# Half-array transposes, scaling after the value product, and relative logits on four quarter tiles

## The chip, the cores and the metric

The kernel runs on one core of a Trainium2 chip. The metric is device time in microseconds, from the program's start to its end, as the median of several runs. The engines are PE (TensorE: matmuls and transposes, with PEld for the loading of its weights), DVE (VectorE), ACT (ScalarE), POOL (GpSimd) and SP (SyncE, which here issues every DMA).

## The reference

All data are float32. The input x has 8 images of 256 channels, 64x64 pixels. One layer follows:

```python
x = x + conv(_ln_c(x), wq, wkv, height_rel, width_rel, w_out, b_out)   # halo attention
t = _to_tokens(x)
t = t + ffn(_ln_t(t), U_*, V_*, b_*)                                    # recurrence over 4096 tokens
# inside conv: 8 heads of 32 channels; each 8x8 block of queries sees a window of 14x14 keys
attn = einsum('bnqd,bnkd->bnqk', q * SCALE, k) + _pos_bias(q, height_rel, width_rel)
attn = softmax(where(mask, min, attn))
out = einsum('bnqk,bnkd->bnqd', attn, v)        # then w_out and b_out
```

The position bias is a sum of two relative logits: q times a table of 27 height vectors and q times a table of 27 width vectors, each gathered by the distance of key and query. Keys outside the image are masked.

## The kernel before

The attention stage goes over 64 rows of blocks (8 images x 8 rows; a row is 8 blocks of 8x8 pixels, 512 pixels). The recurrence stage comes after it, steps through the tokens in 16 chunks that run side by side, and is not touched by the change.

A row is cut into eight slots, u = 0 to 7: two blocks (a duo) times one group of four heads (g). For one slot PE computes scores (L562): eight matmuls on four 64x64 tiles of the array, queries by 196 keys. The relative logits are folded into the contraction: of the 64 channels of a head pair's tile, 32 hold q and 32 hold relative logits, against a one-hot pattern on the side of the keys. DVE takes the negative maximum (`largest`, L991), ACT four exponentials with their sums (`weigh`, L848), DVE the reciprocal of the sums (`invert_sums`, L997), POOL divides the probabilities by the sums (`divide_probs`, L1241). Two slots later PE transposes the probabilities (`turn_probs`, L572): eight transposes, each of 128 queries by 98 keys. ACT and DVE copy them out of PSUM (`keep_turned`, L855 and L1002), and PE multiplies them with the values (`weigh_values`, L590, four tiles of 32 columns). DVE copies the result of a duo to SBUF (`keep_result`, L1007).

Between these, each slot has a share of the work for other rows, written out by hand in `first_part` and `last_part`: the projections of keys, values, queries for the row after next (L492, L513), of the output for the row before (L492), the means, variances and spread factors of two layer norms (L441, L446, L453), and the relative logits of the next row. These are made by `relate` (L538, L542), twice a row: once for the four even blocks and once for the odd ones. Its weights hold four heads on the diagonal, 128 channels by 128 logits, and each matmul takes 128 channels to 64 logits, in two column halves of the array. All logits of one call lie in one PSUM bank, MISC_A, and DVE adds the mask and puts them into the query tiles (`place_relative`, L982, four pieces a call).

The order on each engine is the order of the code. Engines wait for each other through semaphores that count up. A bank of PSUM is one buffer: the score banks are written again only when the exponentials before are done, the bank O_BANK only when the result of the duo before is kept. Key and value windows, queries and x are double buffered by row. SP goes through one fixed list a row: it stores keys, waits for their landing, loads the next row's key windows in four DMAs, stores values, waits for their landing, loads value windows in 16 DMAs, then moves residual, sums and norms.

In the trace each float32 matmul of the program is two records, a transpose is one.

## Time and profile before

| | |
|---|---|
| time, median of 3 runs (range) | 4363.6 us (4363.17 to 4368.56) |
| profiled execution, its own time | 4365.6 us, span of its instructions 4363.9 us |
| granted TensorE clock, mean over the span | 0.993 of 2.4 GHz |
| busy: PE, PEld | 4289.0 us (98%), 3383.7 us (78%) |
| busy: ACT, DVE, POOL | 2666.2 us (61%), 2391.4 us (55%), 1792.8 us (41%) |
| attention stage, recurrence stage | from 0 to about 2737 us, from there to the end |

How to read it: the page gives the busy time of an engine and its share of the span, then groups of instructions by line. Matmuls are pipelined, so the time of a record is longer than its share of PE; what a record costs is read from the start of one to the start of the next. "Idle before" is the time in which an engine had nothing to do ahead of an instruction, and the name behind the arrow is what ended that time. Where a line of the timeline has no such bracket, the engine went on without a pause that the profile shows.

### The profile page before, as it was taken

The page shows a single profiled execution, that of the slowest core. Times are in us where ns is not written, and L with a number is a line of the kernel's source. Part 1 is how long each engine was busy: PE and PEld are TensorE (multiplying, and loading weights), DVE is VectorE, ACT ScalarE, POOL GpSimd, SP SyncE. Part 2 cuts the span into 40 slices and gives each one's busy share as a digit, 9 for nine tenths or more (in the row PEclk, how much of TensorE's full clock was granted, in tenths as well). Part 3 has the DMA queues.
Part 4 walks back from the last instruction along what each step waited for, and adds up shares of the span by engine and source line. Part 5 has one row for each costly group of instructions (what it writes and reads, how often), then busy time and mean ns, then how long its engine had stood idle before and what let it go on. Part 6 is the DMA issues. An engine that isn't in the chain of part 4 may idle for free. (4 is left out here: it accounts for less than half of the span.)

```text
span 4363.9 us, 137536 instructions
## 1 busy us (share of the span) xinstructions
PE 4289.0 (98%) x52160; PEld 3383.7 (78%) x52160; DVE 2391.4 (55%) x4057; ACT 2666.2 (61%) x7799; POOL 1792.8 (41%) x1165
## 2 busy tenths in 40 slices
PE   7999999999999999999999998999999999999998
PEld 5667766777667667776676775899999999999997
DVE  4666666666666666666666665333333333333333
ACT  4777777777777777777777775344444444444443
POOL 3555555555555555555555554101222222222221
PEclk9999999999999999999999999999999999999999
DMA  5455555555555555555555554401022022022000
GB/s 162 125 140 133 144 138 136 140 135 139 142 133 145 131 143 142 134 140 142 132 146 134 139 132 135 137 0 77 0 115 115 0 115 115 0 115 87 28 38 39
DMA packets 737115, 485.24 MB, mean 111 GB/s; under 512 B 548842, under 2 KB 682730, under 8 KB 733036
## 3 DMA queue, kind: packets, MB, share of 16 engines
q1 hardware_dynamic: 736748, 479.46, 39.8%
q8 instruction: 339, 5.55, 0.5%
q14 instruction: 28, 0.23, 0.0%
HBM read 310.79 MB, written 168.57 MB: 110 GB/s over the span
## 5 line engine op out<-in xcount | busy, mean ns | idle before, releaser
L848 ACT ACTIVATE arena<-ps,arena 128x196 f32<-128x196 f32 x2048 | 840.0, 422 | 728.0 <-PE ps L572 541.6
L1241 POOL TENSOR_TENSOR arena<-arena 128x784 f32<-128x784 f32 x512 | 764.3, 1493 | 1213.4 <-DVE arena L997 1210.6
L916 ACT ACTIVATE arena<-ps,gate_bias 128x128 f32<-128x128 f32 x1824 | 569.2, 363 | 869.5 <-PE ps L761 869.5
L761 PEld LDWEIGHTS ps<-arena 128*128 128x128 f32 x7296 | 862.6, 192 | 17.7 <-DVE arena L1144 1.8
L761 PE MATMUL ps<-arena 128*128 128x128 f32 x7296 | 864.0, 275 | 1.9 <-DVE arena L1144 1.6
L752 PE MATMUL ps<-arena 128*128 128x256 f32 x3648 | 840.6, 381 | 4.0 <-issue 4.0
L752 PEld LDWEIGHTS ps<-arena 128*128 128x128 f32 x3648 | 673.3, 191 | 82.4 <-issue 4.3
L991 DVE TENSOR_REDUCE arena<-ps 128x4 f32<-128x784 f32 x512 | 499.1, 975 | 434.5 <-PE ps L562 429.4
L492 PE MATMUL ps<-arena 128*128 128x512 f32 x1536 | 726.3, 603 | 2.0 <-DVE arena L965 1.4
L838 ACT ACTIVATE arena<-arena 32x512 f32<-32x512 f32 x512 | 582.2, 1137 | 9.7
L1136 DVE TENSOR_TENSOR arena<-arena 128x256 f32<-128x256 f32 x304 | 129.4, 426 | 836.5 <-ACT arena L916 836.5
L572 PE MATMUL ps<-arena 128*98 128x128 f32 x4096 | 557.2, 279 | 4.6 <-POOL arena L1241 4.1
L1301 POOL TENSOR_TENSOR arena<-arena 128x1024 f32<-128x1024 f32 x64 | 189.8, 2966 | 874.6 <-DVE arena L1144 874.6
L562 PEld LDWEIGHTS ps<-arena 64*64 64x64 f32 x8192 | 264.2, 132 | 269.3 <-issue 247.7
L562 PE MATMUL ps<-arena 64*64 64x196 f32 x8192 | 458.8, 339 | 11.9 <-ACT arena L848 11.9
L492 PEld LDWEIGHTS ps<-arena 128*128 128x128 f32 x1536 | 275.0, 193 | 251.2 <-issue 248.9
L572 PEld LDWEIGHTS ps<-arena 128*98 128x98 f32 x4096 | 428.0, 128 | 53.5 <-POOL arena L1241 6.6
L848 ACT ACTIVATION_READ_ACCUMULATOR arena<-ps,arena 128x1 f32 x2048 | 416.2, 203 | 0.0
L1002 DVE COPY arena<-ps 98x512 f32<-98x512 f32 x512 | 352.9, 689 | 112.1 <-PE ps L572 108.2
L982 DVE TENSOR_TENSOR arena<-ps,arena 32x512 f32<-32x512 f32 x512 | 352.0, 687 | 60.4 <-PE ps L542 46.3
L590 PEld LDWEIGHTS ps<-arena 98*32 98x32 f32 x16384 | 253.2, 110 | 153.4 <-issue 147.2
L590 PE MATMUL ps<-arena 98*32 98x64 f32 x16384 | 336.0, 223 | 7.1 <-DMA arena<-v_scratch 4.3
(70 smaller groups left out, 4230.6 us busy)
## 6 DMA issues: line engine op xcount, KB each, us to landing
arena<-v_scratch SPq DMA_DIRECT2D x1024, 98.0 KB
arena<-in_x SPq DMA_DIRECT2D x128, 512.0 KB, 4.3
arena<-k_scratch SPq DMA_DIRECT2D x256, 225.5 KB
arena<-tn_scratch SPq DMA_DIRECT2D x9, 4096.0 KB, 21.4
k_scratch<-arena SPq DMA_DIRECT2D x64, 512.0 KB, 3.7
v_scratch<-arena SPq DMA_DIRECT2D x64, 512.0 KB, 5.0
t_scratch<-arena SPq DMA_DIRECT2D x256, 128.0 KB, 4.4
tn_scratch<-arena SPq DMA_DIRECT2D x256, 128.0 KB, 3.2
```

The lines of the kernel that those rows point to most:

```text
L492: last = mm(ps[:, bank, :], w[:, kt, m * P:(m + 1) * P], rhs(kt), start=(kt == 0), stop=(kt == G - 1))
L562: last = mm(ps[Q * par:Q * par + Q, S_BANK + hl, 256 * a:256 * a + KEYS], q_a[n[1] % 2][dims, pair, i, Q * hl:Q * hl + Q], keys_of(k_line[ ...
L572: last = nc.tensor.transpose(ps[0:KH, PT_BANK + kh, P * s:P * s + P], probs[u % BUFS][:, s, KH * kh:KH * kh + KH], ident)
L590: last = mm(ps[D * j:D * j + D, O_BANK, lo:lo + Q], v_t[n[1] % 2][0:KH, 2 * duo + par, kh, D * h:D * h + D], p_t[u % 2][0:KH, kh, slot, Q ...
L752: mm(dst[:, m], w_u[:, k, kt, P * m:P * m + P], src[:, kt], start=(m == 0 and kt == 0), stop=False, skip_group_check=True)
L761: last = mm(ps[:, 3 * (r // 2 % 2) + k, lo:lo + COLS], w_h[:, k, kt, P * m:P * m + P], prev[:, kt, :], start=False, stop=(m == G - 1 and k ...
L838: copy(dst.rearrange("p (x o) q -> p o x q", o=2), q_b[n[1] % 2][lo:lo + D, g, :].rearrange("p (o q x) -> p o x q", q=Q, o=2), ACT.Copy)\
L848: last = copy(probs[u % BUFS][:, s, :], ps[:, S_BANK + s // 2, 256 * (s % 2):256 * (s % 2) + KEYS], ACT.Exp, bias=nmx[u % BUFS][:, s:s + 1 ...
L916: last = nc.scalar.activation(gate[k][:, COLS * m:COLS * m + COLS], ps[:, 3 * (r // 2 % 2) + k, COLS * (G * (r % 2) + m):COLS * (G * (r % ...
L991: nc.vector.tensor_reduce(nmx[u % BUFS], s, AX_X, ALU.max, negate=True).then_inc(mx_ready, 1)
L1002: cp(p_t[u % 2][0:KH, 1].rearrange("p l q -> p (l q)"), ps[0:KH, PT_BANK + 1, :]).then_inc(pt1_evac, 1)
L1241: nc.gpsimd.tensor_tensor(probs[u % BUFS], probs[u % BUFS], rc[u % BUFS].unsqueeze(2).to_broadcast([P, HPG, KEYS]), ALU.mult)\
```

## The change

1. **Scaling behind the value product.** POOL no longer divides the probabilities. It spreads the four reciprocals of a slot over 32 columns each (`spread_inverses`, a copy to 128x128). PE transposes that tile into the other half of O_BANK (`spread_sums`), ACT copies it to SBUF for each duo (`keep_wide`), and DVE multiplies the value product by it where it copied before (`keep_result`). `turn_probs` waits for the exponentials alone.
2. **Row-tiled transposes.** The probabilities are transposed in sixteen pieces of 64 queries by 98 keys, alternately from the upper and the lower 64 partitions, into two different banks. A bank then holds one block of the duo.
3. **Relative logits as four 64x64 tiles.** The tables keep their two diagonal halves alone (`own_half`). `relate` runs once a row: channels 0 to 63 and 64 to 127, even and odd blocks, make four tiles; the two channel halves write to two banks, MISC_A and STAT_BANK.
4. **Other work dealt out anew.** Key, value, query and output projections use the banks MISC_B and MISC_A in turn and are spread over the slots in halves (`slots`); means, spreads, `place_relative`, `centre`, `scale`, `residual` and POOL's squares stand in other slots; xn has two buffers.

SP's list is not changed.

```diff
             def turn_probs(n, u):
-                pe.wait_ge(pn_ready, count(n, UNITS, u + 1))
+                wait_alone(pe, p_ready, count(n, UNITS, u + 1))
+                await_alone(pe, pt0_evac, count(n, UNITS, u))
+                await_alone(pe, pt1_evac, count(n, UNITS, u))
                 for kh in range(2):
-                    await_(pe, (pt0_evac, pt1_evac)[kh], count(n, UNITS, u))
                     for s in range(HPG):
-                        last = nc.tensor.transpose(ps[0:KH, PT_BANK + kh, P * s:P * s + P],
-                                                   probs[u % BUFS][:, s, KH * kh:KH * kh + KH], ident)
-                    last.then_inc(pt_ready, 1)
+                        for par in range(2):
+                            rows = slice(Q * par, Q * par + Q)
+                            lo = Q * (HPG * kh + s)
+                            last = nc.tensor.transpose(ps[0:KH, PT_BANK + par, lo:lo + Q],
+                                                       probs[u % BUFS][rows, s, KH * kh:KH * kh + KH], ident[rows, rows])
+                            if kh == 1 and s == HPG - 1:
+                                last.then_inc(pt_ready, 1)
+
+            def spread_sums(n, u):
+
+                duo, g = divmod(u, G)
+                pe.wait_ge(rc_spread, count(n, UNITS, u + 1))
+                if g == 0:
+                    await_(pe, o_evac, count(n, DUOS, duo))
+                nc.tensor.transpose(ps[:, O_BANK, G * P + P * g:G * P + P * g + P], rcs[u % BUFS], ident).then_inc(rc_wide, 1)
...
+            def relate(n):
+
+                pe.wait_ge(q_evac, count(n, 2, 2))
+                await_(pe, xn_ready, count(n, 1, 2), ROWS)
+                await_(pe, tn_ready, count(n, 1, -3))
                 qv = q_b[n[1] % 2].rearrange("p g (o r c x) -> p g o r c x", o=2, r=BLK, c=BLK)
-                rv = ps[:, MISC_A, :].rearrange("p (g r c x) -> p g r c x", g=G, r=BLK, c=BLK)
-                halves = (slice(0, P // 2), slice(P // 2, P))
+                tiles = [(slice(Q * pair, Q * pair + Q), slice(Q * odd, Q * odd + Q), odd,
+                          ps[:, (MISC_A, STAT_BANK)[pair], :].rearrange("p (g r c x) -> p g r c x", g=G, r=BLK, c=BLK))
+                         for pair, odd in ((0, 0), (1, 1), (0, 1), (1, 0))]
                 for y in range(BLK):
-                    for cols in halves:
-                        mm(rv[cols, :, y, :, :], rely[:, y, cols], qv[:, :, odd, y, :, :], start=(y == 0), stop=False,
+                    for dims, to, odd, rv in tiles:
+                        mm(rv[to, :, y, :, :], rely[dims, y, :], qv[dims, :, odd, y, :, :], start=(y == 0), stop=False,
                            skip_group_check=True)
...
+            def keys(n, m, kts=both):
...
+                        await_(pe, r_evac, count(n, HEADS, -(HEADS // 2)))
...
             def mean1(n):
...
-                await_(pe, tn_ready, count(n, 1, -5))
+                await_(pe, r_evac, count(n, HEADS, -HEADS))
...
+            def keep_wide(n, duo):
+
+                await_(act, o_evac, count(n, DUOS, duo))
+                act.wait_ge(rc_wide, count(n, UNITS, G * duo + G))
+                act.wait_ge(o_ready, count(n, UNITS, G * duo + G))
+                copy(wide, ps[:, O_BANK, G * P:2 * G * P], ACT.Copy).then_inc(wide_kept, 1)
...
             def keep_result(n, duo):
                 await_(dve, y_ready, count(n, 2, -2))
+                dve.wait_ge(wide_kept, count(n, DUOS, duo + 1))
                 dve.wait_ge(o_ready, count(n, UNITS, G * duo + G))
-                cp(o_b[n[1] % 2][:, :, P * duo:P * duo + P], ps[:, O_BANK, 0:G * P].rearrange("p (g q) -> p g q", g=G))\
-                    .then_inc(o_evac, 1)
...
+                tt(o_b[n[1] % 2][:, :, P * duo:P * duo + P], ps[:, O_BANK, 0:G * P].rearrange("p (g q) -> p g q", g=G),
+                   wide.rearrange("p (g q) -> p g q", g=G), ALU.mult).then_inc(o_evac, 1)
...
-            def divide_probs(n, u):
-                pool.wait_ge(rc_ready, count(n, UNITS, u + 1))
-                nc.gpsimd.tensor_tensor(probs[u % BUFS], probs[u % BUFS],
-                                        rc[u % BUFS].unsqueeze(2).to_broadcast([P, HPG, KEYS]), ALU.mult)\
-                    .then_inc(pn_ready, 1)
+            def spread_inverses(n, u):
+
+                await_alone(pool, rc_wide, count(n, UNITS, u - 3))
+                wait_alone(pool, rc_ready, count(n, UNITS, u + 1))
+                nc.gpsimd.tensor_copy(rcs[u % BUFS].rearrange("p (j d) -> p j d", d=D),
+                                      rc[u % BUFS].unsqueeze(2).to_broadcast([P, HPG, D])).then_inc(rc_spread, 1)
...
              def step(n):
...
                     if exists(ahead):
                         if u == 2:
                             keep_keys(ahead, 1)
-                        if u == 6:
-                            keep_queries(ahead, 0)
+                        if u in (3, 4):
+                            keep_values(ahead, u - 3)
                     if exists(after):
                         place_queries(after, u)
...
-                        if u in (2, 3):
-                            keep_values(ahead, u - 2)
-                        if u == 6:
-                            keep_queries(ahead, 1)
+                        if u in (6, 7):
+                            keep_queries(ahead, u - 6)
+                    if u == 1 and exists(before):
+                        keep_wide(before, DUOS - 1)
+                    if u in (3, 5, 7):
+                        keep_wide(n, (u - 3) // 2)
                     weigh(n, u)
```

PE in slots 0 and 1 of a row, before. L572 is the turning of the probabilities, L453 a spread factor, L538 and L542 a relate, L562 scores, L590 the value product, L441 a mean and L492 a projection.

```order
L572 MATMUL ps<-arena 98x128 x8
L453 MATMUL ps<-arena 128x128 x4
L538 MATMUL ps<-arena 64x2x32 x16
L542 MATMUL ps<-arena 64x16x4 x16
L562 MATMUL ps<-arena 64x196 x8
L590 MATMUL ps<-arena 32x64 x16
L572 MATMUL ps<-arena 98x128 x8
L441 MATMUL ps<-arena 128x512
L492 MATMUL ps<-arena 128x512 x2
L562 MATMUL ps<-arena 64x196 x8
```

The relate of slot 0 has half of the row's blocks; a second one of the same form stands in slot 4. The key projection of slot 1 is one half of the keys (two matmuls).

The same two slots now. L583 is the turning, L545 and L549 the relate, L594 the transpose of the spread reciprocals (`spread_sums`), L569 scores, L610 the value product, L498 a projection.

```order
L583 MATMUL ps<-arena 98x64 x16
L545 MATMUL ps<-arena 64x2x32 x32
L549 MATMUL ps<-arena 64x16x4 x32
L594 MATMUL ps<-arena 128x128
L569 MATMUL ps<-arena 64x196 x8
L610 MATMUL ps<-arena 32x64 x16
L583 MATMUL ps<-arena 98x64 x16
L498 MATMUL ps<-arena 128x512 x3
L594 MATMUL ps<-arena 128x128
L569 MATMUL ps<-arena 64x196 x8
```

The whole relate stands in slot 0, the spread factor has gone to slot 7 and the mean to slot 2. Slot 1 has three matmuls of the key projection, and a single 128x128 transpose stands ahead of every slot's scores.

DVE in slots 1 and 2, before: L982 are pieces of relative logits, L1002 the copy of turned probabilities, L997 the reciprocal, L991 the maximum, L1007 the copy of a result, L943 the centring of the first norm.

```order
L982 TENSOR_TENSOR arena<-ps,arena 32x2x4x64
L1002 COPY arena<-ps 98x512
L997 RECIPROCAL arena<-arena 128x4
L982 TENSOR_TENSOR arena<-ps,arena 32x2x4x64 x3
L991 TENSOR_REDUCE arena<-ps 128x4
L1007 COPY arena<-ps 128x2x128
L1002 COPY arena<-ps 98x512
L997 RECIPROCAL arena<-arena 128x4
L943 TENSOR_TENSOR arena<-arena,ps 128x1024
L991 TENSOR_REDUCE arena<-ps 128x4
```

Now, from the piece that ends slot 0: L1027 are the pieces, L1036 the maximum, L1048 the copy, L1042 the reciprocal, L1054 the scaled result.

```order
L1027 TENSOR_TENSOR arena<-ps,arena 32x2x4x64
L1036 TENSOR_REDUCE arena<-ps 128x4
L1027 TENSOR_TENSOR arena<-ps,arena 32x2x4x64 x3
L1048 COPY arena<-ps 98x512
L1042 RECIPROCAL arena<-arena 128x2x2
L1027 TENSOR_TENSOR arena<-ps,arena 32x2x4x64
L1036 TENSOR_REDUCE arena<-ps 128x4
L1027 TENSOR_TENSOR arena<-ps,arena 32x2x4x64 x3
L1054 TENSOR_TENSOR arena<-ps,arena 128x2x128
L1048 COPY arena<-ps 98x512
L1042 RECIPROCAL arena<-arena 128x2x2
```

Three pieces now stand directly behind the maximum of slot 0 and three behind that of slot 1, and the centring of the first norm has left slot 2.

## Rows read from the trace of the kernel before

**Rows 1.** Stretches: us; busy by engine and records; PE clock, DMA share, GB/s

```profile
500.00:2400.00 1900.00, 1900.00 (x29429) 1327.75 (x29426) 1271.70 (x2014) 1369.19 (x4021) 1030.98 (x730) 1.00 0.56 138
2737.00:4345.00 1608.00, 1605.45 (x10944) 1511.50 (x10944) 594.90 (x1219) 742.23 (x2162) 345.91 (x139) 1.00 0.15 63
```

**Rows 2.** PE in time, one row: start us, us, line, shape, records

```profile
1515.95 1.08 PE L572 MATMUL ps<-arena 128*98 128x128 f32 x8
1516.87 0.60 PE L453 MATMUL ps<-arena 128*128 128x128 f32 x4
1517.40 1.15 PE L538 MATMUL ps<-arena 128*64 128x64 f32 x32
...
1519.41 0.89 PE L562 MATMUL ps<-arena 64*64 64x196 f32 x16
1520.24 0.65 PE L590 MATMUL ps<-arena 98*32 98x64 f32 x32
1520.82 1.08 PE L572 MATMUL ps<-arena 128*98 128x128 f32 x8
1521.74 1.02 PE L441 MATMUL ps<-arena 128*128 128x512 f32 x2
1522.60 1.88 PE L492 MATMUL ps<-arena 128*128 128x512 f32 x4
1524.41 0.89 PE L562 MATMUL ps<-arena 64*64 64x196 f32 x16
...
1547.97 3.60 PE L492 MATMUL ps<-arena 128*128 128x512 f32 x8
1551.50 0.90 PE L562 MATMUL ps<-arena 64*64 64x196 f32 x16
...
1557.48 0.75 PE L572 MATMUL ps<-arena 128*98 128x128 f32 x5
```

**Rows 3.** PE's weight loads in time, two short windows of that row

```profile
1519.41 0.15 PEld L562 LDWEIGHTS ps<-arena 64*64 64x64 f32 x4
...
1520.82 0.18 PEld L572 LDWEIGHTS ps<-arena 128*98 128x98 f32 x2
```

**Rows 4.** The page's groups: busy us, mean ns of one, idle before

```profile
L1241 POOL TENSOR_TENSOR arena<-arena 128x784 f32<-128x784 f32 x512 | 764.3, 1493 | 1213.4 <-DVE arena L997 1210.6
...
L562 PEld LDWEIGHTS ps<-arena 64*64 64x64 f32 x8192 | 264.2, 132 | 269.3 <-issue 247.7
...
L492 PEld LDWEIGHTS ps<-arena 128*128 128x128 f32 x1536 | 275.0, 193 | 251.2 <-issue 248.9
L572 PEld LDWEIGHTS ps<-arena 128*98 128x98 f32 x4096 | 428.0, 128 | 53.5 <-POOL arena L1241 6.6
...
L982 DVE TENSOR_TENSOR arena<-ps,arena 32x512 f32<-32x512 f32 x512 | 352.0, 687 | 60.4 <-PE ps L542 46.3
```

**Rows 5.** All engines in time, last row, from scores to scores

```profile
2680.28 0.89 PE L562 MATMUL ps<-arena 64*64 64x196 f32 x16 [1.21 <-ACT arena L848]
...
2681.24 0.97 DVE L991 TENSOR_REDUCE arena<-ps 128x4 f32<-128x784 f32 x1 [0.89 <-PE ps L562]
...
2682.24 0.42 ACT L848 ACTIVATE arena<-ps,arena 128x196 f32<-128x196 f32 x1 [1.62 <-DVE arena L991]
...
2684.12 0.40 PE L562 MATMUL ps<-arena 64*64 64x196 f32 x4 [1.07 <-ACT arena L848]
```

**Rows 6.** SP's waits, 500 to 2500 us: us in total, times, longest

```profile
SPq L235 <- DMA v_scratch<-arena: 224.0, 49, 5.9
SPq L235 <- DMA k_scratch<-arena: 148.2, 48, 4.6
SPq L235 <- DVE arena L970: 100.8, 46, 4.4
SPq L235 <- ACT arena L811: 26.8, 33, 1.8
```

**Rows 7.** DVE groups by line, 1000 to 2000 us

```profile
L1007 DVE COPY arena<-ps 128x256 f32<-128x256 f32 x96 | 39.8, 415 | 0.0
```

More of the change, by code:

```diff
@@ L617, in weigh_next, with slots @@
                     weigh_values(row(n, -1), u + UNITS - 2)
-            def first_part(n):
-                before, past, late = row(n, -1), row(n, -2), row(n, -3)
-                after, ahead, far = row(n, 1), row(n, 2), row(n, 3)
+            def slots(n):
+                before, past, after, ahead, far = row(n, -1), row(n, -2), row(n, 1), row(n, 2), row(n, 3)
                 turn_next(n, 0)
-                if exists(late):
-                    spread2(late)
                 if exists(after):
-                    relate(after, 0)
+                    relate(after)
+                spread_next(n, 0)
                 scores(n, 0)
@@ L654, in first_part @@
                 turn_next(n, 4)
-                if exists(after):
-                    relate(after, 1)
+                if exists(ahead):
+                    values(ahead, 1, range(1, 2))
+                if exists(before):
+                    output(before, 0)
+                spread_next(n, 4)
                 scores(n, 4)
@@ L902, in _ @@
             end = (0, ROWS - 1)
[L903 to L904 removed]
+            keep_turned(end, UNITS - 2)
+            keep_turned(end, UNITS - 1)
+            keep_wide(end, DUOS - 1)
             act.wait_ge(consts, 16 * 10)
```

255 lines of the change are left out of this document (129 added, 126 removed).

## The prediction

> **What bounds the kernel now.** I read the busy time by stretch first [rows 1]. The program has two stages. The attention stage lasts until about 2737 us, the recurrence fills the rest, and the change touches only the first. From 500 to 2400 us PE is busy 1900.00 of 1900 us at a granted clock of 1.00, that is 2.4 GHz, while ACT stands at 72%, DVE at 67% and POOL at 54%. Since a busy PE can hide waits between its instructions, I then read PE in order of time over one row of blocks [rows 2]. No line carries an idle time with a releaser, and one row later the same instruction starts 41.53 us after the first (1515.95 to 1557.48). So in the steady part PE waits for nobody; a row costs what PE's instruction stream costs, and it is priced from start to start.
>
> These prices follow from [rows 2]. Eight records of a projection take 3.53 us to the next scores (1547.97 to 1551.50), four take 1.81 (1522.60 to 1524.41): one record is 0.43, and 0.09 is left over. That 0.09 is the pause when the array goes from full size to small tiles. Four transposes of 128 columns take 0.53 up to a relate, so 0.11 each and the same 0.09. Eight turned probabilities take 0.92 (1520.82 to 1521.74): 8 x 0.11, and 0.04 for the first weight load after a switch, which no matmul covers. Scores take 0.83, the value product 0.58. A relate takes 2.01 for 64 records that run two at a time: less 0.09 and 0.05 for pause and first load, 0.058 for each pair of 64 columns.
>
> Behind PE stands SP, which issues the loads and stores in a fixed order. In 2000 us, 48 rows, it waited 100.8 + 26.8 us for DVE and ACT [rows 6], 2.65 us a row. The other waits are for its own stores to land. So SP needs about 41.5 - 2.65 = 38.9 us a row by itself.
>
> **The change, part by part, per row of eight slots.**
>
> Turned probabilities: eight transposes become sixteen of half the rows and half the columns, in pairs on the upper and lower half of the array. No row shows a transpose in half an array. The nearest is the relate's pair of 64 columns on two tiles, 0.058. Eight pairs and the first load are 0.51 instead of 0.92, so 8 x 0.41 = 3.28 less. Bounds: a pair cannot go under half of 0.11; without any overlap sixteen records of 0.058 cost 0.97, which is 0.4 a row more than before. I take 0.058, because four score tiles on both array halves have their loads issued within 0.15 us although one lasts 0.13 [rows 3, 4], so the halves work at once.
>
> Relate: the same 128 records a row, now four at a time. The value product runs four tiles of 64 columns at (0.58 - 0.11)/8 = 0.059 a group, the pitch of the relate's pairs. So 32 groups cost 1.87 instead of 3.74: 1.87 less, between that and nothing.
>
> Inverse sums turned by PE: eight new transposes of 128 columns, 0.11 each: 0.88 more.
>
> Changes of tile shape: before, a row has 26 (three in a slot, four in the two slots with a relate). After, turned probabilities, full-size work, scores and product each have their own shape: four in a slot, five in slot 0, so 33. Seven pauses of 0.09 make 0.63. The first load after a switch is uncovered too: 0.05 for the small shapes. For 128 columns no row shows it exposed; the load's mean is 193 ns against 132 for 64 columns [rows 4], so I add the difference: 0.11, in five slots. With two spread transposes and one more in slot 0 and one relate fewer that is 0.65, between 0.35 and 0.65. Together 1.28 more.
>
> PE's own work: 41.53 - 3.28 - 1.87 + 0.88 + 1.28 = 38.54 us a row.
>
> New waits. In slots 1 and 2 DVE places three relative pieces behind its maximum. From the start of the scores the maximum is over after 0.96 + 0.97 = 1.93 [rows 5], three pieces of 0.69 [rows 4] end at 4.0, and PE comes to the second key projection, and in slot 2 to the mean, at 0.83 + 0.58 + 0.60 + 0.11 + 4 x 0.43 = 3.84 (in slot 2 two of the four records are four value records of half the columns). With the time of a signal that is 0.25 in each: 0.5, bounds 0 and 1.0. Row: 39.0.
>
> What costs nothing, and its cover. The division on POOL (8 x 1.49, [rows 4]) goes, but no PE instruction of the steady rows waited for it, so its going gains nothing; a copy of 128 elements for 784 takes its place. Scores, maximum, exponentials and the next scores form a loop that in the last row, with little else to do, takes 3.84 us (2680.28 to 2684.12, [rows 5]). The shortest new slots are slot 0 (0.60 + 2.01 + 0.25 + 0.83 + 0.58 = 4.27) and slots 6 and 7 (4.42), so the loop keeps a margin of 0.4. Into it ACT gets four copies a row, each ahead of the exponentials; one of that size took DVE 0.41 [rows 7]. It can start when the product of the slot is over, about 1.55 after the scores began, and ends at 2.0, where exponentials began at 1.96: covered but for some 0.05. Uncovered, the four would cost 4 x 0.41 x 62 = 102 us. The multiplication in place of DVE's copy lies between 0.41 and 0.69 and stands behind a maximum, with time to spare.
>
> The sum: PE asks 39.0, SP 38.9. Both loops depend on each other through double buffers, and SP's landings scatter (longest 5.9 against a mean of 4.6 us, [rows 6]), so neither hides the other's late rows. I take 39.2. Against 41.53 that is 2.33 us, over 62 rows (two at the ends have other limits) 144 us. The profiled execution took 4365.6: 4221. The median of the runs is 2 us lower: 4220. Likeliest range, rows of 38.7 to 39.9: 4185 to 4265.
>
> **A rule of the Trainium skill against the relate.** The value product puts 32 records with their pause into 0.58 us, 0.018 each [rows 2]. The page "TensorE: Matmul & The Clock Gate", section "Wait — 56ns, not 53.3ns?", says that starts never follow closer than about 25 ns, however small the matmul. By that the 128 records of the relates would need 3.2 us instead of 1.87 and the time would be 4302; the trace disagrees wherever tiles alternate, so the measurement decides.
>
> **The rivals.**
> A, slower: transposes on half an array do not overlap, so that both halves pass one after the other. For it: no row shows one, and each row of turned probabilities ran alone on the whole array [rows 2]. Against it: matmuls do overlap across halves [rows 3]. Then a slot's transposes cost 0.97, the row 41.53 + 0.4 - 1.87 + 0.88 + 1.28 = 42.2, and the time 4363.6 + 62 x 0.7 = 4405. The point from which it decides: a pair of 0.106 us makes the row as long as before.
> B, SP or a new wait binds: the second half of the values is now kept one slot later, and SP stores them, waits for the landing and only then issues 16 loads. Any scatter is now without the 2.65 us of reserve. Rows of 40.3: 4363.6 - 62 x 1.2 = 4288, from 4265 to 4325. A loss of the relate's gain alone would land here too.
> C, loads in turn: the second load of 98 columns starts 0.045 after the first (two records end after 0.18 where one lasts about 0.13, [rows 3]). If the two halves load in turn, a pair costs 0.09, a slot 0.76, a row 40.5, with waits 41.0: 4331.
>
> **How the numbers follow.** Likeliest 0.60, B 0.17, C 0.07, A 0.12, and 0.04 for something unnamed on either side. The range from 4180 to 4332 takes in the likeliest, B and C. Less than 0.2% (9 us) cannot be told from no change. Faster: 0.60 + 0.17 + 0.07 + 0.01 = 0.85; slower: A, 0.12; same 0.03.
>
> **What would show it.** Right: PE in time shows sixteen half-size transposes in about 0.5 us from start to next start plus a pause of 0.09, a whole relate in about 2.0, and rows of 39.2; PE waits are small and lie at the key projection of slot 1 and the mean of slot 2; SP's waits for DVE and ACT are nearly gone. Wrong: transposes that take 0.9 (A) or 0.75 (C); PE waiting for loads of v_scratch or k_scratch (B); PE waiting for exponentials before the scores in most slots, which would mean that the copy on ACT is not covered.

## The result and the profile after

The changed kernel takes 4327.0 us (median of 4 runs, 4324.9 to 4335.6) against 4363.9 us; the ratio is 0.992, with an interval from 0.990 to 0.993. It is 37 us faster where 144 were forecast: the direction is right, and three quarters of the gain are missing. The time lies inside the range of 4180 to 4332 only because that range takes in rivals B and C; the likeliest case was 4185 to 4265. The recurrence stage did not change (from the last scores to the end 1657.0 us before, 1657.1 after), so the loss is one of the attention stage.

From here a "row" is measured from the start of one relate to the start of the next, and its mean is taken over the rows of 500 to 2400 us. It was 41.57 us before, was to be 39.2, and is 41.06. Over 62 rows that is 0.51 x 62 = 32 of the 37 us; the rest lies outside that stretch.

The first view is again the busy time of the stretch in the middle of the attention stage, for the kernel after; columns as in [rows 1].

```profile
500.00:2400.00 1900.00, 1824.21 (x33181) 1197.44 (x33176) 1271.83 (x2036) 1446.24 (x4267) 604.46 (x740) 0.99 0.56 140
```

In [rows 1] PE was busy 1900.00 of 1900 us. Now it is idle for 76 us, although it runs more records (33181 instead of 29429). An engine that was the bound has begun to wait. POOL fell from 1030.98 to 604.46 us, as the division went. Which waits PE has, its list of waits over the same stretch says: line, what ended the wait, us in total, times, longest.

```profile
PE ps L549 <- issue: 20.7, 23, 1.7
PE ps L456 <- POOL arena L1275: 13.2, 42, 0.3
PE ps L444 <- DVE arena L1027: 12.2, 46, 0.3
PE ps L610 <- issue: 7.0, 9, 1.4
PE ps L498 <- DVE arena L1027: 6.5, 25, 0.3
PE ps L583 <- issue: 5.3, 7, 1.1
PE ps L545 <- issue: 4.3, 7, 1.1
PE ps L569 <- issue: 1.3, 3, 0.7
```

The kernel before has no entry in this list. There are two families. Three waits for data last 0.3 us each: the mean in slot 2 (L444) and, in 25 of 47 rows, the second key projection in slot 1 (L498) wait for DVE's relative pieces (L1027), and the spread factors in slot 6 (L456) wait for POOL (L1275, `invert2`, the second layer norm). The waits that end by "issue" are another kind: nothing that the profile knows of was missing. They are here called stops. There is about one a row, up to 1.7 us long, and they lie at small tiles: relate (L545, L549), value product (L610), turned probabilities (L583), scores (L569). Lines of full-size work have next to none.

Two rows of PE in order of time show both families (start us, us, engine, line, shape, records, idle before).

```profile
1454.98 1.16 PE L545 MATMUL ps<-arena 64*64 64x64 f32 x64
1455.96 1.20 PE L549 MATMUL ps<-arena 64*64 64x64 f32 x64
1457.10 0.33 PE L594 MATMUL ps<-arena 128*128 128x128 f32 x1
1457.35 0.89 PE L569 MATMUL ps<-arena 64*64 64x196 f32 x16
...
1458.76 0.66 PE L583 MATMUL ps<-arena 64*98 64x64 f32 x16
1459.35 1.98 PE L498 MATMUL ps<-arena 128*128 128x512 f32 x4
1461.60 1.10 PE L498 MATMUL ps<-arena 128*128 128x512 f32 x2 [0.27 <-DVE arena L1027]
1462.53 0.27 PE L594 MATMUL ps<-arena 128*128 128x128 f32 x1
...
1465.69 1.03 PE L524 MATMUL ps<-arena 128*128 128x256 f32 x4
1466.98 1.10 PE L444 MATMUL ps<-arena 128*128 128x512 f32 x2 [0.27 <-DVE arena L1027]
...
1485.05 0.66 PE L583 MATMUL ps<-arena 64*98 64x64 f32 x16
1486.02 0.62 PE L456 MATMUL ps<-arena 128*128 128x128 f32 x4 [0.32 <-POOL arena L1275]
...
1494.21 0.66 PE L583 MATMUL ps<-arena 64*98 64x64 f32 x16
1494.80 1.16 PE L545 MATMUL ps<-arena 64*64 64x64 f32 x64
1495.78 0.99 PE L549 MATMUL ps<-arena 64*64 64x64 f32 x54
1498.26 0.44 PE L549 MATMUL ps<-arena 64*64 64x64 f32 x10 [1.49 <-issue]
...
1536.41 1.16 PE L545 MATMUL ps<-arena 64*64 64x64 f32 x64
```

The first row has no stop: 1454.98 to 1494.80 is 39.82. Against [rows 2], the turned probabilities take 0.59 to the next line instead of 0.92 (1458.76 to 1459.35), the relate's 128 records 2.12 instead of twice 2.01.

The waits are dearer from start to start than the bracket says, since a matmul's drawn end lies behind its share of PE. Four key records take 1.82 to the next record where nothing stops them, here 2.25 (1459.35 to 1461.60). Four value records take 0.86, here 1.29 (1465.69 to 1466.98). A slot's transposes with the spread behind them take 0.59, here 0.97 (1485.05 to 1486.02). That is 0.43, 0.43 and 0.38. Behind each of the two longer waits the first record takes 0.07 more than another, since its weight load has no matmul over it any more: two key records and the way to the next line take 0.93 instead of 0.86 (1461.60 to 1462.53). Together the three waits cost 1.39 in this row. So a row without waits and stops is 39.82 - 1.39 = 38.43 of PE's own work, against the 38.54 of the prediction.

In the mean the waits cost less, about 1.2 a row: 0.50 for the mean, 0.39 for POOL, and 0.33 for the key projection. In 16 of 46 rows the key projection has no wait at all. In these PE came from the spread of slot 0 (L594) to the first key record in 2.8 to 3.6 us, instead of 2.25 in the row above (1457.10 to 1459.35): stops on the way had held it up, and the pieces were done when it came. So stops and waits for data partly cover each other.

The second row, from 1494.80 to 1536.41, takes 41.61. Within the relate PE stood still after 54 of 64 records of L549, and the relate took 3.83 (1494.80 to the next line at 1498.63) where the row before it took 2.12: 1.71 of the 1.79 us by which this row is longer. What happened then is in the view of the DMA queues. This is its line of the instruction queue for the two us from 1496 to 1498 (packets, MB, share of 16 engines).

```profile
q8 instruction: 1, 0.02, 3.0%
```

One packet of 16384 bytes was fetched; by the trace it started at 1496.03, and PE went on at 1498.26, 2.2 us later. From 500 to 2400 us there were 270 such packets for 69128 instructions of PE, its waits counted, so a packet is 256 instructions. Each of the 48 stops of over 0.25 us from one record to the next within relate, product, transposes and scores in that stretch ends 2.2 to 2.8 us after such a transfer started. Over the whole program the profile's page has this for the kernel after, 380 transfers where before there were 339:

```profile
q8 instruction: 380, 6.23, 0.6%
```

The number of transfers is not the point, but the pace. A matmul record and its weight load are two instructions, so the relate's 128 records are a whole transfer's worth in 2.0 us, and the value product and the transposes beside it bring 64 and 32 instructions in 0.58 us each. Before, 256 instructions of the relate took 4 us.

The third loss is the clock. In the middle stretch the trace of before has one time of 3.4 us at a granted clock of 0.50 (1.2 GHz), that of after has seven. One of them by windows (columns as in [rows 1], the clock is the third from the end):

```profile
1567.30:1570.60 3.30, 3.30 (x22) 2.19 (x20) 3.04 (x6) 3.14 (x11) 2.18 (x3) 0.50 0.30 96
1570.70:1574.00 3.30, 3.30 (x70) 2.10 (x69) 1.36 (x3) 1.29 (x4) 0.00 (x0) 1.00 0.34 101
```

PE in that time:

```profile
1567.13 1.00 PE L583 MATMUL ps<-arena 64*98 64x64 f32 x16
...
1571.56 0.27 PE L594 MATMUL ps<-arena 128*128 128x128 f32 x1
```

The turned probabilities, the spread factor and four projection records take 4.43 us here; the same lines took 2.79 at full clock (1489.81 to 1492.60). So one such time costs 1.6 to 1.7 us, and six more of them are 10 us in 47 rows, 0.2 a row. In five of the seven, this one too, PE had run for 8 us without a pause before the clock fell.

Last, SP's waits from 500 to 2400 us, the view of [rows 6]:

```profile
SPq L238 <- DMA v_scratch<-arena: 192.7, 46, 6.5
SPq L238 <- DMA k_scratch<-arena: 170.2, 46, 4.9
SPq L238 <- ACT arena L851: 21.3, 29, 2.8
SPq L238 <- ACT arena L846: 3.7, 3, 2.4
```

SP's waits for engines fell from 2.65 us a row to 25.0/47 = 0.5. So its own list now takes 41.06 - 0.5 = 40.5 us a row, not the 38.9 of the prediction. PE waits for no loaded keys or values yet, but there is little left.

### The profile page after: what moved, and what is told of

It reads as the page before. It is cut to its first block and busy times, and to the rows that moved or that the text cites. A ratio compares the mean times of both kernels' runs of the same rounds, so it can differ in the third digit from the quotient of the medians.

```text
span 4325.4 us, 149851 instructions
## 1 busy us (share of the span) xinstructions
PE 4146.9 (96%) x56768; PEld 3173.9 (73%) x56768; DVE 2373.2 (55%) x4057; ACT 2747.9 (64%) x8055; POOL 1182.7 (27%) x1165
## 5 line engine op out<-in xcount | busy, mean ns | idle before, releaser
L498 PE MATMUL ps<-arena 128*128 128x512 f32 x1536 | 764.2, 617 | 14.7 <-DVE arena L1027 11.4
L1036 DVE TENSOR_REDUCE arena<-ps 128x4 f32<-128x784 f32 x512 | 498.9, 974 | 462.1 <-PE ps L569 456.6
L1281 POOL COPY arena<-arena 128x128 f32<-128x128 f32 x512 | 150.4, 294 | 1696.9 <-DVE arena L1042 1692.7
L569 PE MATMUL ps<-arena 64*64 64x196 f32 x8192 | 462.0, 338 | 16.7 <-ACT arena L883 10.8
L498 PEld LDWEIGHTS ps<-arena 128*128 128x128 f32 x1536 | 268.5, 193 | 239.4 <-issue 220.4
L569 PEld LDWEIGHTS ps<-arena 64*64 64x64 f32 x8192 | 267.9, 132 | 232.3 <-issue 206.7
L1027 DVE TENSOR_TENSOR arena<-ps,arena 32x512 f32<-32x512 f32 x512 | 352.1, 688 | 75.1 <-PE ps L549 60.9
L610 PEld LDWEIGHTS ps<-arena 98*32 98x32 f32 x16384 | 254.7, 110 | 163.2 <-issue 157.7
L1048 DVE COPY arena<-ps 98x512 f32<-98x512 f32 x512 | 349.9, 683 | 19.6 <-PE ps L583 17.5
L610 PE MATMUL ps<-arena 98*32 98x64 f32 x16384 | 339.8, 222 | 14.8 <-issue 9.6
L583 PE MATMUL ps<-arena 64*98 64x64 f32 x8192 | 340.6, 223 | 7.3 <-issue 6.4
L890 ACT ACTIVATE arena<-ps 98x512 f32<-98x512 f32 x512 | 310.7, 607 | 5.0 <-PE ps L583 5.0
```

The source lines that it names most:

```text
L498: last = mm(ps[:, bank, :], w[:, kt, m * P:(m + 1) * P], rhs(kt), start=(kt == 0), stop=(kt == G - 1), skip_group_check=True)
L569: last = mm(ps[Q * par:Q * par + Q, S_BANK + hl, 256 * a:256 * a + KEYS], q_a[n[1] % 2][dims, pair, i, Q * hl:Q * hl + Q], keys_of(k_line[ ...
L583: last = nc.tensor.transpose(ps[0:KH, PT_BANK + par, lo:lo + Q], probs[u % BUFS][rows, s, KH * kh:KH * kh + KH], ident[rows, rows])
L610: last = mm(ps[D * j:D * j + D, O_BANK, lo:lo + Q], v_t[n[1] % 2][0:KH, 2 * duo + par, kh, D * h:D * h + D], p_t[u % 2][0:KH, par, kh, slo ...
L1027: tt(to_all[to:to + D, :, a, odd::2, Q * hl:Q * hl + Q], ps[lo:lo + D, (MISC_A, STAT_BANK)[a], :].rearrange("p (g q x) -> p g x q", g=G, x ...
L1036: nc.vector.tensor_reduce(nmx[u % BUFS], s, AX_X, ALU.max, negate=True).then_inc(mx_ready, 1)
```

## The experiments

The explanation had three parts. **W**: PE's order sets the row, and the waits for DVE and POOL cost 1.2 a row. **F**: PE runs out of instructions where 256 of them pass in less time than the next transfer takes, 0.9 a row. **S**, the rival: SP's list is the real floor, and PE's stops only fill the time. Where an expectation counts gaps (the stops), they are taken from start to start; the table has the idle time that the profile puts to "issue", which is a little less. It has of the waits, too, only what the profile draws as idle. In the table, all after the median time are of 500 to 2400 us; the row is in us, the others are totals in us.

| kernel | time, us | row | stops ("issue") | PE's other waits | SP's waits for engines |
|---|---|---|---|---|---|
| changed kernel | 4327 | 41.06 | 39 | 35 | 25 |
| relate on two tiles | 4370 | 41.72 | 2 | 36 | 76 |
| full transposes | 4382 | 42.01 | 16 | 3 | 118 |
| relate split, keys ahead | 4341 | 41.24 | 25 | 54 | 48 |
| earlier spread | 4306 | 40.70 | 40 | 22 | 32 |
| + two pieces ahead | 4271 | 40.20 | 45 | 8 | 2 |
| + scores between | 4274 | 40.08 | 17 | 33 | 0 |
| + keys behind | 4269 | 40.11 | 10 | 29 | 0 |
| height only | 4249 | 40.14 | 4 | 74 | 0 |
| keys behind, ACT stores | 4262 | 39.80 | 11 | 27 | 160 |
| two pieces, ACT stores | 4276 | 40.07 | 37 | 4 | 166 |
| changed kernel, ACT stores | 4334 | 41.04 | 42 | 34 | 224 |
| height only, ACT stores | 4191 | 38.79 | 5 | 33 | 96 |

**Relate on two tiles.** The relate of the changed kernel goes two tiles at a time, all else as it is.

```diff
-                for y in range(BLK):
-                    for dims, to, odd, rv in tiles:
+                for some in (tiles[0::2], tiles[1::2]):
+                    for y in range(BLK):
+                        for dims, to, odd, rv in some:
...
```

> The changed kernel, but the relate runs two tiles at a time (first the two of the even diagonal... that is tiles 1 and 3, then 2 and 4), so its 256 matmul and load records take about 4 us instead of 2. Rows of blocks now take 41.06 us on average; without gaps PE's own work is 38.5. Theory F (PE's instruction supply): 48 long gaps from 500 to 2400 us (44 us, 0.95 a row) all end 2.2 to 2.8 us after a transfer of the instruction queue began, since 256 instructions are used up in 2 us there. Then fewer than 12 such gaps remain, a row is 41.06 + 1.87 - 0.95 - 0.2 = 41.8 and the time about 4373. Rival R (four small tiles that write two banks disturb each other): the gaps in the relate's own lines (30 of 48) go, those in the scores, value products and transposes (18) stay; about 4385. Rival S (SP's list of DMAs sets the row by now, 40.5 us of its own): the row stays under 41.5, time under 4355.

Measured: 4370.5 us, ratio to before 1.001 (0.999 to 1.002), where F said 4373. PE's waits are these:

```profile
PE ps L456 <- POOL arena L1276: 13.1, 42, 0.3
PE ps L444 <- DVE arena L1028: 11.6, 44, 0.3
PE ps L498 <- DVE arena L1028: 11.0, 43, 0.3
PE ps L550 <- issue: 1.9, 3, 1.0
```

The same instructions, issued at half the pace in one place, have no stops to speak of; the waits for data stay. So the stops belong to the pace of the relate, not to the number of instructions. The edit also takes away the four tiles at a time, the cause that rival R names; but R let the stops in scores, product and transposes stay, and they went too. And four tiles at a time are worth 43 us, not the 1.87 x 62 = 116 that their records save: nearly 1 us a row goes to the stops that they bring.

**Full transposes.** Eight transposes of 128 rows instead of sixteen of 64 in the changed kernel.

```diff
-                        for par in range(2):
-                            rows = slice(Q * par, Q * par + Q)
...
+                        last = nc.tensor.transpose(ps[0:KH, PT_BANK + kh, P * s:P * s + P],
+                                                   probs[u % BUFS][:, s, KH * kh:KH * kh + KH], ident)
...
```

> The changed kernel with the turning of probabilities as before: eight transposes of 128 rows instead of sixteen of 64; everything else of the change stays. If the half-array transposes give what their pitch shows (0.41 us a slot less, minus seven pauses of 0.09 and loads of 0.64 a row): 41.06 + 3.28 - 1.27 = 43.1 us a row with all gaps left, time 4450. F: with 256 instruction records fewer a row the gaps shrink, by up to 0.6 a row: 42.5 to 43.1, 4415 to 4450. If the gain of the transposes was given back at a place that binds anyway (S, or waits for DVE and ACT): under 4370.

Measured: 4382.3 us, 1.003 (1.001 to 1.005), which none of the three expectations had: the time lies between 4370 and 4415. PE's own work grows, and with it the three waits leave the list of waits, since PE now comes later. From start to start a part of them is left: four value records and the way to the mean take 1.06 here, between the 0.86 without a wait and the 1.29 of the changed kernel. The stops fall to 16 us. So the transposes on halves give 55 us, where they save PE 2.0 x 62 = 124 us of work; the rest is handed on to waits and stops.

**Relate split, keys ahead.** The relate's halves go around the scores of slot 0, half a key projection stands ahead of them, and DVE's four first pieces follow in slot 1.

```diff
-                if exists(after):
-                    relate(after)
+                if exists(ahead):
+                    keys(ahead, 0, range(0, 1))
                 spread_next(n, 0)
+                if exists(after):
+                    relate(after, (0,))
                 scores(n, 0)
+                if exists(after):
+                    relate(after, (1,))
...
```

> The changed kernel with the relate cut in two: its height half ahead of the scores of slot 0, its width half behind them (same tile shape, so no pause is added), one half of the first key projection moved from slot 1 to slot 0, and all four first relative pieces on DVE placed in slot 1. No 256 records in a row then take under 2.7 us by their pitch. F: gaps that end after an instruction transfer fall from 48 to under 15, and the wait for DVE at the key projection goes: row 41.06 - 0.8 - 0.4 - 0.2 = 39.6, time about 4240. R: the gaps in the relate stay: 40.6, 4300. S: gaps go, but SP's list binds at 40.4 and PE waits for v_scratch: about 4287.

Measured: 4340.7 us, 0.995 (0.993 to 0.997): 14 us slower than the changed kernel, and 100 us over what F said. The stops fell, from 39 to 25 us, less than expected, and the key projection of slot 1 came earlier and the pieces it waits for later:

```profile
PE ps L498 <- DVE arena L1034: 29.0, 36, 1.0
```

The expectation was wrong in that it let the wait for DVE go, while the edit enlarged it. So this run gives no price for the stops.

**Earlier spread.** The first spread of a row waits until DVE has read the second variance (which is why it waited: both use one bank), no longer until POOL has inverted it.

```diff
-                await_(pe, rstd2_ready, count(n, 1, -4))
+                await_(pe, floored2, count(n, 1, -4))
```

> The changed kernel, where the first spread of slot 6 waits for the second norm's floor on DVE instead of its power on POOL. In 42 rows PE waited there 0.3 us (13 us from 500 to 2400 us by the profile, 0.39 us of start-to-start time a row). If PE's order sets the row, this is 0.35 a row: 62 x 0.35 = 22 us, 4305. S, or the wait only moves into the next gap: above 4318.

Measured: 4306.2 us, 0.987 (0.985 to 0.989). The wait for POOL is gone, its 0.38 a row came off the time nearly whole (21 of 24 us), and SP, which waits 32 us instead of 25, was no floor here. W holds for this wait.

**Two pieces ahead.** On top of it, DVE's pieces are dealt out anew; PE's order is the same.

```diff
-                        place_relative(after, range(1, 4))
+                        place_relative(after, range(2, 4))
...
-                            place_relative(after, range(5, 8))
+                            place_relative(after, range(6, 8))
...
-                        place_relative(after, range(4 * u, 4 * u + 1))
+                        place_relative(after, range(4 * u, 4 * u + 2))
```

> Edit, on top of the kernel whose first spread waits for the floor of the second variance (4306 us): DVE adds two relative pieces instead of one ahead of its maximum in slots 0 and 1, and two instead of three behind it in slots 1 and 2; PE's order is unchanged. There DVE stood idle for 0.99 and 0.60 us ahead of the maximum, and PE waited for the last piece at the second key projection of slot 1 (0.38 us a row from start to start) and at the mean of slot 2 (0.5). Theory W (PE's order with these waits sets the row): both waits go, 62 x 0.85 = 53 us less, 4253. Theory S (SP's own list sets the floor; it still waited 31.5 us for engines in 48 rows, 0.65 a row): at most 62 x 0.65 = 40 us less, 4266 or more, and PE begins to wait for loaded keys or values. Theory E (what DVE does earlier delays the exponentials and the wait moves to the next scores): 4300 or more. The gaps that end 2 to 3 us after a transfer of the instruction queue started stay: 40 to 55, about 44 us in 500 to 2400 us.

Measured: 4271.5 us, 0.979 (0.977 to 0.982). Both waits for DVE are gone. Part of a row of PE without a long stop:

```profile
1787.91 1.16 PE L545 MATMUL ps<-arena 64*64 64x64 f32 x64
...
1792.55 2.84 PE L498 MATMUL ps<-arena 128*128 128x512 f32 x6
...
1799.25 1.02 PE L444 MATMUL ps<-arena 128*128 128x512 f32 x2
...
1826.63 1.15 PE L545 MATMUL ps<-arena 64*64 64x64 f32 x60
```

The six key records run through, the mean has no bracket, and the row takes 38.72 (1787.91 to 1826.63). Of that 0.31 is a short stop in the value product of slot 0, which takes 0.89 here and 0.58 elsewhere; the rest, 38.41, is PE's own work again. But the mean row is 40.20, the time lies nearer to S (4266) than to W (4253), and SP's waits for engines have come to their end:

```profile
SPq L238 <- DMA v_scratch<-arena: 200.2, 47, 5.7
SPq L238 <- DMA k_scratch<-arena: 158.6, 47, 4.5
SPq L238 <- ACT arena L851: 2.2, 2, 1.8
```

SP waits for engines 2.2 us in 47 rows, and its list takes 40.1 us a row. Its longest entry, by SP in order of time, is the issue of 16 value loads:

```profile
1501.57 15.72 SPq L302 DMA_DIRECT2D arena<-v_scratch  x16
...
1518.21 3.61 SPq L313 DMA_DIRECT2D tn_scratch<-arena  x4
```

**Scores between.** On the kernel with the earlier spread: scores of slot 0 between the halves of the relate, key projections where they were.

```diff
-                    relate(after)
+                    relate(after, 0)
                 spread_next(n, 0)
                 scores(n, 0)
+                if exists(after):
+                    relate(after, 1)
                 weigh_next(n, 0)
```

> Edit, on top of the 4306 us kernel: the scores of slot 0 are issued between the height half and the width half of the relate, the key projections stay whole where they were, and DVE adds four pieces in slot 1 behind the first maximum, two ahead of the second and two in slot 2. Before the width half end and the key projection of slot 1 PE has 0.58 + 0.60 + 0.1 + 1.72 = 3.0 us of other work, four pieces take 2.8, so the waits go as in the kernel with two pieces ahead of the maximum. Theory F (256 instructions in less than what a page of instructions takes to arrive leave PE without any): the densest stretch of 256 instructions lasts 3.0 us instead of 2.3, the gaps fall from 44 to some 25 us as in the other kernel that split the relate, 62 x 0.4 = 25 us less than the kernel with two pieces ahead: about 4230. Theory N (the gaps do not depend on how the instructions stand): gaps stay at 44 us, 4253. Theory S: 4266 or more.

**Keys behind.** The same, and half of the first key projection moved behind the relate's second half.

```diff
+                if exists(ahead):
+                    keys(ahead, 0, range(0, 1))
                 weigh_next(n, 0)
...
-                    keys(ahead, 0)
+                    keys(ahead, 0, range(1, 2))
```

> Edit: as the kernel with the scores of slot 0 between the halves of the relate, and the first half of the first key projection (0.86 us in 4 instructions) moved from slot 1 to behind the width half. It adds one change of tile shape, 0.2 us a row, 12 us. Theory F: the stretch of 256 instructions behind the scores now lasts 3.8 us, its gaps go (some 20 of the 25 us that are left), 62 x 0.35 = 22 us less, so 4220 in all; gaps under 12 us in 500 to 2400 us. Theory N: gaps as in the other, time 12 us more than it. Theory S: 4266 or more.

Measured: 4274.3 us, 0.982 (0.978 to 0.985), and 4268.8 us, 0.980 (0.977 to 0.982). The stops fell as F says, from 45 to 17 and to 10 us, although the relate still runs on four tiles; under N they would have stayed. But the time did not follow: F alone would have given 4230 and 4220. The scores now come 1 us sooner after those of slot 7 and wait for the exponentials (24 and 23 us in these two, 1.3 with two pieces ahead), and SP waits for no engine in either. These runs do not tell the two causes apart.

**Height only.** The kernel with two pieces ahead, without the relate's width half, so that the output lacks the relative width term and PE has 1.0 us less to do a row.

```diff
-                for c in range(BLK):
-                    for dims, to, odd, rv in tiles:
-                        last = mm(rv[to, :, :, c, :], relx[dims, odd, c, :], qv[dims, :, odd, :, c, :], start=False,
...
```

> Edit: the kernel with two pieces ahead of the maximum, and the width half of the relative logits is left out (64 of the 128 records of a row; the output lacks the relative width term). PE's own work falls by 64 records in 32 pairs... of 0.97 us a row by the timeline (the width half's records take 0.97 to 1.05). Theory W + F: the time of the kernel with two pieces ahead less 62 x 1.0, and less most of the gaps in the relate, 62 x 0.6: about 4253 - 62 - 37 = 4155. Theory W alone (the gaps are not tied to the relate's instructions): 4253 - 62 = 4191. Theory S (SP's list, about 40 us a row): no gain against the kernel with two pieces ahead, 4250 or more, with PE waiting for loads.

Measured: 4249.2 us, 0.974 (0.972 to 0.976), about as S said (4250 or more): of more than 60 us of work and most of the stops, only 22 came off the time. PE waits for loaded values at the value product (L606):

```profile
PE ps L606 <- DMA arena<-v_scratch: 42.7, 25, 5.0
PE ps L565 <- ACT arena L879: 24.4, 41, 1.1
```

**Stores of tn_scratch issued by ACT.** Of SP's list, four stores of 3.6 us a row go to ACT, one in each of slots 0, 2, 4 and 5. With that they also leave SP's DMA queue for one of ACT's; the runs do not tell the two effects apart. The same edit was made to four kernels.

```diff
-                if exists(row(n, -2)):
-                    store_norm(row(n, -2))
...
+                    if u in (0, 2, 4, 5) and exists(row(n, -3)):
+                        store_norm(row(n, -3), (0, 2, 4, 5).index(u))
                     weigh(n, u)
```

On the kernel with keys behind:

> Edit: the kernel with the scores between the halves of the relate and half a key projection behind them (4269 us); SP no longer issues the four stores of tn_scratch in a row (3.5 us of its list), ACT issues one in each of slots 0, 2, 4 and 5, where it waits 1.2 to 1.9 us for a maximum. Theory S (SP's list of 40.1 us a row is the floor of this kernel): the list falls to 36.6, PE stops waiting for loaded values, and the row is what PE's order asks, 38.54 + 0.2 for the added change of shape + 0.5 wait for exponentials at the first scores + 0.2 gaps + 0.4 clock = 39.8: 4269 - 62 x 0.3 = 4250. Theory P (PE's own order is the floor already): 4266 or more. Theory A (an issue costs ACT as much as SP, 0.9 us, and the exponentials come later): 4290 or more.

On the kernel with two pieces ahead:

> Edit: the kernel with two relative pieces ahead of the maximum in slots 0 and 1 (4271 us), and the four stores of tn_scratch issued by ACT instead of SP. Theory S: the row is 38.54 + 1.05 gaps + 0.3 clock = 39.9 instead of 40.2, 4271 - 62 x 0.3 = 4252, and PE waits for no loads of values. Theory P: 4268 or more. Theory A: 4290 or more.

On the changed kernel:

> Edit: the changed kernel (4327 us) as it is, with the four stores of tn_scratch issued by ACT instead of SP. If SP's list did not set the changed kernel's row (its waits for engines, 0.5 us a row, say that it had reserve): 4320 to 4332, the same. If it did: 4305 or less.

On the kernel with the height half only:

> Edit: the kernel without the width half of the relative logits (4249 us, its output lacks the relative width term), with the four stores of tn_scratch issued by ACT instead of SP. In it PE waited 42.7 us in 47 rows, 0.9 a row, for loaded values, and SP waited for no engine. Theory S (SP's list of 40.1 us a row is what held that kernel): the list falls to 36.6, the wait goes and the time falls by 62 x 0.9 = 56 us or somewhat more, 4165 to 4195. Theory P (PE's order holds it, the waits for values are incidental): 4235 or more.

Measured: 4262.2 us (0.978, 0.976 to 0.980), 4275.7 (0.980, 0.978 to 0.982), 4334.3 (0.994, 0.992 to 0.996) and 4191.2 (0.960, 0.958 to 0.963). In the last the wait for loaded values is gone and SP waits again:

```profile
PE ps L563 <- ACT arena L877: 27.5, 43, 0.8
PE ps L496 <- DVE arena L1035: 5.2, 17, 0.3
PE ps L543 <- issue: 4.3, 6, 1.0
```

The time falls by 58 us, as S said (56 or somewhat more), and the row from 40.14 to 38.79. Of these 1.35 us the wait for values was 0.9; the clock gave some 0.4, with 4 times at half clock in the stretch instead of 15. So SP's list of 40.1 us was the floor of that kernel.

In the others it was not shown to be. With 3.5 us a row of reserve for SP, the kernel with two pieces ahead takes the same time (row 40.07 for 40.20), and the changed kernel is no faster (row 41.04 for 41.06). The one with keys behind is 7 us faster, which is inside the intervals of the two ratios (0.977 to 0.982 and 0.976 to 0.980) and between what S (4250) and P (4266 or more) said; its row is 0.31 shorter, but it had 2 times at half clock in the stretch against 10, and 8 x 1.7 us in 48 rows is 0.28. So S is right of a floor at 40.1, which the changed kernel, at 41.06, had not reached; with two pieces ahead PE's row happened to be as long as SP's list. There it is 38.4 of own work, 1.0 of stops, 0.2 of other waits and 0.2 of half clock, 39.8 of 40.2.

With SP out of the way one would like to read a price for the stops. Between the two complete kernels with ACT stores, two pieces ahead and keys behind, the stops differ by 37 - 11 = 26 us in 48 rows, 0.54 a row. The one with fewer stops pays 0.5 for exponentials and 0.2 for a change of shape; its rows are still 0.27 shorter, but it had 2 times at half clock against 9 (7 x 1.7 us in 48 rows, 0.25). So this pair does not give a price; the neighbouring rows above and the relate on two tiles do.

The fastest version that computes the whole output is the kernel with keys behind and ACT stores: 4262 us, 65 us less than the changed kernel and 2.2% less than before.

## Why the prediction was right or wrong

**PE's own prices: right.** Transposes of half the rows overlap (a slot from 0.92 to 0.59), four score-sized tiles of the relate run at twice the pace, and the pauses at changes of shape cost what was set. Without waits and stops a row takes 38.43 by the timeline of the changed kernel and 38.41 with two pieces ahead, against 38.54. With that, rivals A and C fall: they ask 0.97 and 0.76 a slot for the turned probabilities without the pause, and the trace has 0.59 with it. That C's numbers, a row of 41.0 and 4331 us, lie beside the measured 41.06 and 4327 is chance, as its mechanism is not there.

**"New waits": mis-sized.** The term was 0.5, with bounds 0 and 1.0; it measured about 1.2. The two places were named, but a wait there costs 0.5 instead of 0.25. The sum let DVE's pieces release PE at about 4.1 us after the scores start, and it was 4.25 (1457.35 to 1461.60), while PE's arrival at 3.84 was right within 0.02; and 0.07 came on top for a weight load that the wait uncovers. For the key projection a wait came in 25 of 47 rows only.

A third wait, for POOL in slot 6 (0.38), was not there at all. Under "What costs nothing" the prediction speaks of POOL's division alone, for which no PE instruction of the steady rows waited; POOL's other work it does not price. The slots became shorter, while POOL's two inversions behind the variances (1.0 us each) did not; a cover has to be priced against the new slot, not the old one. The earlier spread shows it: 21 us for one changed wait.

**A term that was missing: the supply of instructions.** This is the largest miss: the prediction put nothing for it. It measured 39 us idle and 44 from start to start in 47 rows, 0.93 a row, with nothing of the kind in the profile before. The prediction read from the value product that records may follow each other after 0.018 us and took that pace for the relate too. While instructions are there the relate keeps it (64 records in 0.98, 1454.98 to 1455.96, so 0.015 each), and the floor of 25 ns that the Trainium skill gives ("TensorE: Matmul & The Clock Gate", section "Wait — 56ns, not 53.3ns?") is not what this trace shows for small tiles that alternate. But the product holds that pace for 0.58 us, and the relate for 2.0: a pace read from a short burst says nothing of a burst as long as a refill. The Trainium skill's page "Runtime: NRT & Kernel Launch", section "Instruction fetch mechanics", says that instructions are refilled in blocks of 256 while the engine works on the block before, and that the cost of crossing is mostly hidden. The trace of before agrees: it has no such stop. That of after does not where the relate's 256 instructions last 2.0 us.

**The clock: not in the sum.** Seven times at half clock (1.2 GHz) instead of one, 0.25 a row in all. What brings them was not isolated: they number 2 to 15 in the kernels run, without a plain order by stops or waits. The cause stays open.

Together 38.4 + 1.2 + 0.9 + 0.25 = 40.8, of 41.06. The rest, 0.1 for a few single waits included, is not accounted for.

**"SP 38.9": too low, and not what decided.** SP's waits before were taken as its whole reserve. But what is left is mostly its waiting for its own stores and the time of its loads, and neither stands still: the 16 loads of values alone take 15.7 us to issue in a row of the kernel with two pieces ahead. Its list takes 40.1 us when nothing else holds it. So the forecast of 39.2 could hardly have been reached with this list even without stops: the kernel with the height half only has 1.0 us less for PE to do and stays at 40.14 until its list is shortened. Rival B had the mechanism of a list without reserve, and the measured time lies 2 us above its upper end; but what it named, PE waiting for v_scratch or k_scratch, is not in the changed kernel. It appears only in faster ones, and as the bound only with the height half alone.

**The copies on ACT: covered**, as said. PE's waits for ACT are 1.3 us in the whole stretch.

## What to carry to other kernels

Price a faster inner step by its instructions too: where many small tiles run at once, count how long the densest 256 instructions last, and put long, full-size work between such bursts. When one engine's work shrinks, go through every wait that was hidden, with the new and shorter slot, and deal out the other engines' work into their idle times first; here the earlier spread and the two pieces ahead were worth 56 us, more than the change itself. Subtracting an engine's visible waits gives its reserve only if its other times do not move.

## What the runs showed of the hardware

- A refill of 256 instructions (16384 bytes) took 2.2 to 2.8 us from the start of its transfer until PE went on, at a DMA share of 0.56; stops of up to 1.7 us came where relate, product, transposes and scores ran through such a block faster.
- Transposes of 64 rows on the upper and the lower half of the array overlap: eight pairs and the pause behind them in 0.59 us, where eight of 128 rows took 0.92.
- ACT issues a store without a visible cost to its exponentials, in slots in which it waits for DVE: the changed kernel with four such stores a row has the same row (41.04 for 41.06) and a time within the intervals (4334 for 4327).
- The granted clock fell to 0.50 for 3.4 us at a time, in the changed kernel mostly while PE ran without a pause; one such time cost 1.6 to 1.7 us.
